# Attention block: one transpose of all sixteen maxima columns of a group, and a stacked operand laid out side by head

## The chip, the cores and the metric

One Trainium2 chip, one of its cores. The metric is the time of one execution on the device in microseconds (us). Five engines work side by side and wait for each other through semaphores: TensorE (PE in the rows; its weight loads are PEld), VectorE (DVE), ScalarE (ACT), GpSimd (POOL) and SyncE (SP), which here only starts transfers. ACT starts some transfers too (ACTq in the rows). Hereafter a difference under 0.2%, or 1.6 us, counts as none: that is about what repeated timings of this kernel can tell.

## The reference, cut to what matters

A block with adaptive layer norms: attention and a gated feed-forward part, for 8 sequences of 512 tokens and 256 features, 16 heads of 16 dimensions. The change touches only the attention's softmax.

```python
    q = jnp.concatenate([q_c, q_r], axis=-1)
    scale = 1.0 / np.sqrt(2 * HEAD_DIM)
    scores = jnp.einsum('bqhd,bkhd->bhqk', q, k) * scale
    attn = jax.nn.softmax(scores, axis=-1)
    out = jnp.einsum('bhqk,bkhd->bqhd', attn, v_c).reshape(b, s, HEADS * HEAD_DIM)
    return out @ w_out
```

Each head's query and key have 32 dimensions: 16 of its own and 16 rotary ones that all heads share. The softmax needs, for each head and query, the maximum over the 512 keys.

## The kernel before, in words

**Two stages.** The first does attention for all 8 sequences in one software pipeline, written out in full; the second does the feed-forward part in a loop over sequences. The change is in the first. A *body* of the first stage has 16 *steps* (`STEPS`). There are 9 bodies: a lead-in (`FIRST`, no scores yet), then one for each sequence. The function `body` of each engine goes through the steps; `TASKS` (line 189) says which extra piece of work goes to which step, and that table sets the order of all engines.

**Groups.** The 16 heads come in 4 groups of 4 (`J = 4`, `NG = 4`); tokens come in 4 tiles of 128 (`TT = 4`). A step handles one group and one tile of 128 keys. For each group there is a stacked operand `stack[g]`, which holds queries (side 0) and keys (side 1) of four heads: 48 partitions of rotary rows, 48 of content rows (high and low parts of the numbers, for precision), and one more row, `MROW`. In that row the query side holds minus the maximum of each query, and the key side ones, so that a product over 97 rows gives a score less its maximum.

**A step on PE** (lines 579 to 630) is eight products of 512 columns, in turns a *max tile* (`max_tile`, line 608: queries by keys, to find the maxima of a group that is 6 steps ahead, `LEAD`) and a *score tile* (`score_tile`, line 616: keys by queries, with the maximum already subtracted). Before the third score tile come the step's tasks and then `prob_v` (line 526), eight products that are probabilities times values. The max tiles of one group take 4 steps.

**The maxima.** For each max tile DVE takes the maximum over the keys (`reduce_max`, line 957) and writes one column of `maxima[g % 2]`, a tile of 128 queries by 4 token tiles by 4 heads. When all 16 columns of a group are there, the task `maxT` comes: PE turns the columns into rows by four transposes, one for each token tile, 128x4 each (line 561), ACT copies the 4x512 result out of PSUM with its sign turned into `neg_max` (line 785), waits for its own result, and starts a transfer of 8 KB into row `MROW` of `stack[g]` (line 787). The first score tile of the group waits for it (`max_loaded`, line 613). `maxT` is in steps 2, 6 and 10 for groups 1 to 3, and in step 14 for group 0 of the next sequence; the scores of those groups begin in steps 4, 8, 12 and in step 0 of the next body.

**Who else writes the stacked operand.** SP starts the transfers of the content rows (`load_stack`, line 335, six of 128 KB a group, pieces of 2 KB) and, once, those of the ones (`load_ones`, line 361). POOL copies the rotary rows to the four heads of a group (`copy_rope`, line 1084), ACT does half of the first of these (line 727). POOL's queue in a body: `copy_rope` of group 3 in step 1, then both `h_lo_parts` (line 1061), which the products of the task `kvrope` in step 3 wait for (`h_lo_done`, line 541); later `copy_rope` of groups 0, 1 and 2 of the next sequence.

**Banks.** PSUM has three banks for max tiles and three for score tiles; a fourth tile waits for the reader of the first (`max_free`, `exp_done`). ACT's exponentials (line 754) read the score tiles.

Of the kernel before, what the change touches and what calls it, by code (L numbers as in the profile page):

```python
# [30 lines left out]
def adaln_block(nc, x_in, first_in, wmod, wq_in, wb_in, w1t, w3t, w2t, trig_in, hada_in, out):  # L31
    f32 = mybir.dt.float32
# [39 lines left out]
    with ctx:  # L72
# [22 lines left out]
        v_new = sb("v_new", [P, TT, D])  # L95
        maxima = [sb(f"maxima{i}", [P, TT, J]) for i in range(2)]
        neg_max = sb("neg_max", [J, S], f32r)
        pv_sb = sb("pv_sb", [P, S])
# [18 lines left out]
        def layer(*tensors):  # L117
# [6 lines left out]
        *stack, probs, parts, v_ones = layer(  # L124
            *((f"stack{g}", [P, J, 2, S], f32r) for g in range(NG)), ("probs", [P, 2, J, S], f32),
            ("parts", [P, DT, 4, S], f32r), ("v_ones", [P, TT, HEADS, HD, 2], f32))
# [180 lines left out]
        def content_part(g, part, side):  # L307

            which = ((Q_HI, K_HI), (Q_HI, K_LO), (Q_LO, K_HI))[part][side]
            return (stack[g][CONTENT_AT + part:CONTENT_AT + 3 * HD:3, :, side, :],  # L310
                    parts[J * HD * (g % 2):J * HD * (g % 2 + 1), g // 2, which, :])

        max_row = lambda g: stack[g][MROW:MROW + 1, :, 0, :]
        TRANSPOSE_AT = 4
# [7 lines left out]
        def _(sp):  # L322
# [36 lines left out]
            def load_ones(g):  # L359

                sp.dma_start(stack[g][MROW:MROW + 1, :, 1, :].bitcast(f32),
                             v_ones[0:1, :, :, :, :].rearrange("p t h d o -> p (t h d o)")).then_inc(ones_set, 16)
# [94 lines left out]
        def _(pe):  # L457
# [73 lines left out]
            def task(k, name):  # L531
# [20 lines left out]
                elif name[0] == "v":  # L552
                    for i in range(2):
                        tokens = slice((2 * n + i) * P, (2 * n + i + 1) * P)
                        last = product(ps[:, bank, i * D:(i + 1) * D],
                                       [(kv[:, tokens], wb_hi[:, 1, :]), (kv[:, tokens], wb_lo[:, 1, :])], 2)
                elif name[:4] == "maxT":
                    nb = k.b + 1 if n == 0 else k.b
                    wait(pe, max_free, TILES * nb + J * TT * (n + 1))
                    for t in range(TT):  # L560
                        last = nc.tensor.transpose(ps[0:J, bank, t * P:(t + 1) * P], maxima[n % 2][:, t, :], ident)  # L561
                elif name[:2] == "fw":
                    pe.wait_ge(hada_sb, 16)
                    pe.wait_ge(w_loaded[2], 16)
                    last = nc.tensor.matmul(ps[:, bank, :], hada[:, :], w2_raw[:, :, :].rearrange("p t d -> p (t d)")[:, n * S:(n + 1) * S],  # L565
                                            start=True, stop=True)
                else:
                    wait(pe, attn_lo_done, DT * k.b)
                    last = project_out(bank, n)
                last.then_inc(misc_full, 1)  # L570

            def body(k):
# [6 lines left out]
                for s in range(STEPS):  # L579
# [18 lines left out]
                    def max_tile(j):  # L598
# [4 lines left out]
                        if k.kinds == FIRST and (mg, qt, j) == (0, 0, J // 2):  # L603
# [3 lines left out]
                        wait(pe, max_free, tile + (1 - max_ago[at]))  # L607
                        nc.tensor.matmul(ps[:, MAXB + max_turn[at], :], stack[mg][0:MROW, j, 0, qt * P:(qt + 1) * P],  # L608
                                         stack[mg][0:MROW, j, 1, :], start=True, stop=True).then_inc(max_full, 1)

                    def score_tile(j):
                        if kt == 0 and j == 0:
                            wait(pe, max_loaded, 16 * (NG * k.b + g + 1))
                        at = J * s + j
                        wait(pe, exp_done, TILES * k.b + (at + 1 - sc_ago[at]))
                        nc.tensor.matmul(ps[:, SCB + sc_turn[at], :], stack[g][0:MROW + 1, j, 1, kt * P:(kt + 1) * P],  # L616
                                         stack[g][0:MROW + 1, j, 0, :], start=True, stop=True).then_inc(sc_full, 1)

# [65 lines left out]
        def _(act):  # L684
# [26 lines left out]
            def body(k):  # L711
                for s in range(STEPS):
# [12 lines left out]
                    if k.kinds == FIRST and s == 10:  # L725
                        act.wait_ge(rope_staged, STAGED)
                        nc.scalar.copy(stack[0][0:3 * HD, J // 2:J, :, :],
                                       rope_rows.bitcast(f32).rearrange("p (o a) s -> p o a s", o=1)
                                       .to_broadcast([3 * HD, J // 2, 2, S])).then_inc(rope_half, 1)
                    for j in range(J):  # L730
# [25 lines left out]
            def read_task(k, name):  # L756
# [24 lines left out]
                elif name[:4] == "maxT":  # L781
                    nb = k.b + 1 if n == 0 else k.b
                    wait(act, max_loaded, 16 * (NG * nb + n))
                    wait(act, misc_full, k.used(name) + 1)
                    nc.scalar.activation(neg_max[:, :], ps[0:J, bank, :], ACT.Copy, scale=-1.0).then_inc(neg_ready, 1)
                    wait(act, neg_ready, NG * nb + n + 1)
# [44 lines left out]
        def _(dve):  # L831
# [122 lines left out]
            def reduce_max(n, mg, qt, j):  # L954
                at = J * (TT * mg + qt) + j
                wait(dve, max_full, TILES * n + at + 1)
                nc.vector.tensor_reduce(out=maxima[mg % 2][:, qt, j:j + 1], in_=ps[:, MAXB + max_turn[at], :],  # L957
                                        axis=AX.X, op=ALU.max).then_inc(max_free, 1)
# [76 lines left out]
        def _(pool):  # L1035
# [43 lines left out]
            def copy_rope(n, g, before, heads=J):  # L1079

                wait(pool, rope_staged, STAGED * (n + 1))
                if before:
                    wait(pool, sc_full, TILES * (n - 1) + J * TT * (g + 1))
                nc.gpsimd.tensor_copy(stack[g][0:3 * HD, 0:heads, :, :],  # L1084
                                      rope_rows.bitcast(f32).rearrange("p (o a) s -> p o a s", o=1).to_broadcast([3 * HD, heads, 2, S])).then_inc(rope_copied[g], 1)

# [139 lines left out]
```

## Time and profile before

| | |
|---|---|
| median of 3 runs | 818.55 us (818.08 to 819.27) |
| the profiled execution | 818.84 us, of which the span from first to last instruction is 816.9 us |
| granted TensorE clock, mean | 0.984 |
| PE busy | 795.7 us, 97% |
| DVE / ACT / POOL busy | 515.7 / 456.1 / 386.3 us |

The profile's rows come from one execution. A row of a timeline has its start in us from the start of the span, its length in us, engine, line, operation, what it writes and reads, and how many instructions are merged in it; in brackets the idle time of the engine before it, and what ended it. Matmuls overlap in the rows, so what one costs PE is the distance from its start to the start of the next. The granted clock is a share of the full 2.4 GHz. The first stage ends at about 530 us.

### The profile page before, as it was taken

What the parts mean: (1) busy time and instruction counts of PE and PEld (TensorE: products, weight loads), DVE (VectorE), ACT (ScalarE), POOL (GpSimd) and SP (SyncE); (2) the same over time, 40 slices, a digit from 0 to 9 for tenths busy, and PEclk for the clock granted to TensorE, in tenths of its full rate; (3) what the DMA queues carried; (4) which work ended last, traced back from release to release, by engine and by line L of the source; (5) the groups of instructions that cost most, each with busy time, mean ns of one, the idle gap of its engine ahead of it and who ended that gap; (6) DMA issues with size and microseconds to landing.
All of it is one profiled execution on the core that took longest, in us unless ns stands there. A gap on an engine that the chain in (4) does not pass through costs nothing.

```text
span 816.9 us, 12521 instructions
## 1 busy us (share of the span) xinstructions
PE 795.7 (97%) x4324; PEld 547.8 (67%) x4324; DVE 515.7 (63%) x926; ACT 456.1 (56%) x854; POOL 386.3 (47%) x299
## 2 busy tenths in 40 slices
PE   5899999999999999999999999999999999999997
PEld 4465555655655655655655654479898898988987
DVE  2878878778778778778778776663534334343342
ACT  3256777677677677676677687752424234241331
POOL 4283556556556656556556651554333414234111
PEclk9769999999999999999999999999999999999999
DMA  5422322322322422421422424010110000001010
GB/s 185 130 66 82 95 66 95 106 63 86 106 62 87 106 62 88 106 67 56 106 62 62 106 61 176 22 27 8 33 33 0 32 0 32 30 3 32 0 33 26
DMA packets 44113, 53.00 MB, mean 65 GB/s; under 512 B 13896, under 2 KB 25416, under 8 KB 44064
## 3 DMA queue, kind: packets, MB, share of 16 engines
q1 hardware_dynamic: 43552, 51.75, 21.8%
q10 hardware_dynamic: 512, 0.62, 0.3%
q8 instruction: 27, 0.44, 0.3%
q14 instruction: 22, 0.18, 0.1%
HBM read 16.39 MB, written 4.47 MB: 26 GB/s over the span
## 4 chain that ended last, share of the span: by engine, by line
PE 91%; DVE 4%; POOL 1%; DMA 1%; ACT 1%; SPq 1%; issue 0%; POOLq 0%; ACTq 0%; DVEq 0%
PE ps L500 29%; PE ps L616 17%; PE ps L608 15%; PE ps L526 15%; PE ps L676 11%; PE ps L506 2%; PE ps L561 2%; DVE maxima L957 1%; DMA wmod_sb<-wmod 1%; DVE rope_s L969 1%; DVE trig L968 1%; DVE kv L971 1%; ACT probs L754 1%; DMA stack<-parts 0%; PE ps L565 0%
## 5 line engine op out<-in xcount | busy, mean ns | idle before, releaser
L957 DVE TENSOR_REDUCE maxima<-ps 128x1 f32<-128x512 f32 x512 | 319.6, 681 | 85.6 <-PE ps L608 85.3
L754 ACT ACTIVATE probs<-ps 128x512 f32<-128x512 f32 x512 | 272.0, 608 | 107.6 <-PE ps L616 107.5
L616 PE MATMUL ps<-stack 97*128 97x512 f32 x512 | 216.6, 427 | 1.1 <-ACT probs L754 1.1
L608 PE MATMUL ps<-stack 96*128 96x512 f32 x512 | 209.9, 417 | 3.5 <-DVE maxima L957 1.9
L616 PEld LDWEIGHTS ps<-stack 97*128 97x128 f32 x512 | 97.1, 191 | 129.3 <-ACT probs L754 65.7
L526 PE MATMUL ps<-probs,v_ones 128*32 128x512 f32 x1024 | 136.4, 605 | 0.0
L804 ACT ACTIVATE silu_sb<-ps 128x512 f32<-128x512 f32 x64 | 38.2, 597 | 162.0 <-PE ps L500 161.9
L1084 POOL CAST stack<-rope_rows 48x4096 fp32r<-48x4096 f32 (+1 forms) x32 | 113.1, 3544 | 23.7 <-DMA rope_rows<-r_hi 23.2
L608 PEld LDWEIGHTS ps<-stack 96*128 96x128 f32 x512 | 100.2, 197 | 29.0 <-DVE maxima L957 10.5
L1006 DVE TENSOR_TENSOR hid<-ps,silu_sb 128x512 f32<-128x512 f32 x64 | 44.2, 690 | 97.4 <-PE ps L500 90.3
L1061 POOL TENSOR_TENSOR h_lo<-h_raw,h_hi 128x512 fp32r<-128x512 f32 x32 | 40.9, 1286 | 88.1 <-ACT h_hi L699 87.8
L500 PE MATMUL ps<-h_hi,w_hi 128*128 128x512 f32 x256 | 80.9, 397 | 0.0
L500 PE MATMUL ps<-h_hi,w_lo 128*128 128x512 f32 x256 | 80.4, 395 | 0.0
L500 PE MATMUL ps<-h_lo,w_hi 128*128 128x512 f32 x256 | 80.2, 394 | 0.0
L676 PE MATMUL ps<-w_lo,hid_hi 128*128 128x256 f32 x256 | 72.4, 283 | 0.0
L676 PE MATMUL ps<-w_hi,hid_lo 128*128 128x256 f32 x256 | 72.4, 283 | 0.0
L676 PE MATMUL ps<-w_hi,hid_hi 128*128 128x256 f32 x256 | 72.4, 283 | 0.0
L1174 POOL TENSOR_TENSOR x<-x,h_raw 128x256 f32 (+1 forms) x32 | 22.5, 736 | 77.2 <-DVE h_raw L1031 77.2
L500 PEld LDWEIGHTS ps<-h_lo,w_hi 128*128 128x128 f32 x256 | 48.3, 188 | 11.3
L500 PEld LDWEIGHTS ps<-h_hi,w_lo 128*128 128x128 f32 x256 | 48.2, 188 | 11.2
L500 PEld LDWEIGHTS ps<-h_hi,w_hi 128*128 128x128 f32 x256 | 47.1, 189 | 10.6 <-issue 0.8
L1031 DVE TENSOR_TENSOR h_raw<-ps,gate_now 128x256 f32<-128x256 f32 x32 | 11.5, 418 | 67.5 <-PE ps L676 67.5
(114 smaller groups left out, 996.2 us busy)
## 6 DMA issues: line engine op xcount, KB each, us to landing
stack<-parts SPq DMA_DIRECT2D x190, 128.0 KB, 2.8
x<-x_in SPq DMA_DIRECT2D x8, 512.0 KB, 4.2
attn<-pv_sb SPq DMA_DIRECT2D x32, 128.0 KB
inv<-inv_dram SPq DMA_DIRECT2D x16, 256.0 KB
out<-x SPq DMA_DIRECT2D x7, 512.0 KB, 3.1
gate_now<-gates_dram SPq DMA_DIRECT2D x16, 128.0 KB, 3.7
wmod_sb<-wmod SPq DMA_DIRECT2D x1, 1024.0 KB, 10.0
w_raw<-w2t SPq DMA_DIRECT2D x1, 1024.0 KB, 5.8
```

Source lines behind the costliest of these rows:

```text
L500: last = nc.tensor.matmul(dst, a, b, start=start and i == 0, stop=i == n_terms - 1)
L526: last = nc.tensor.matmul(ps[2 * HD * j:2 * HD * (j + 1), PVB, :], v_ones[:, pt, J * pg + j, :, :].rearrange("p d o -> p (d o)"), probs[:, ...
L608: nc.tensor.matmul(ps[:, MAXB + max_turn[at], :], stack[mg][0:MROW, j, 0, qt * P:(qt + 1) * P], stack[mg][0:MROW, j, 1, :], start=True, st ...
L616: nc.tensor.matmul(ps[:, SCB + sc_turn[at], :], stack[g][0:MROW + 1, j, 1, kt * P:(kt + 1) * P], stack[g][0:MROW + 1, j, 0, :], start=True ...
L676: last = nc.tensor.matmul(ps[:, OB + t, 0:D], h[:, m, rows], w[:, m, :], start=m == 0 and i == 0, stop=m == HT - 1 and i == 2)
L754: nc.scalar.activation(probs[:, s % 2, j, :], ps[:, SCB + sc_turn[J * s + j], :], ACT.Exp, scale=SCALE).then_inc(exp_done, 1)
L804: nc.scalar.activation(silu_sb[:, m % 2, :], ps[:, GB + m % 2, :], ACT.Silu).then_inc(silu_done, 1)
L957: nc.vector.tensor_reduce(out=maxima[mg % 2][:, qt, j:j + 1], in_=ps[:, MAXB + max_turn[at], :], axis=AX.X, op=ALU.max).then_inc(max_free, 1)
L1006: nc.vector.tensor_tensor(hid[:, m % 2, :], ps[:, UB + m % 2, :], silu_sb[:, m % 2, :], ALU.mult).then_inc(hid_done, 1)
L1061: nc.gpsimd.tensor_tensor(h_lo[:, i, :], h_raw[:, i, :], h_hi[:, i, :].bitcast(f32), ALU.subtract).then_inc(h_lo_done, 1)
L1084: nc.gpsimd.tensor_copy(stack[g][0:3 * HD, 0:heads, :, :], rope_rows.bitcast(f32).rearrange("p (o a) s -> p o a s", o=1).to_broadcast([3 * ...
L1174: nc.gpsimd.tensor_tensor(here, here, y_gated[:, t, :], ALU.add).then_inc(res_done, 1)
```

## The change

- `stack[g]` is laid out side, head, token instead of head, side, token. All readers and writers are re-indexed accordingly; every product reads the same numbers in the same shapes.
- `maxima` becomes 128x16 with the column at `TT * j + qt` (head by head). One transpose of 128x16 gives 16x128 in the place of four of 128x4 giving 4x512.
- ACT's copy to `neg_max` is 16x128 instead of 4x512. The row `MROW` of the query side is now 8 KB in one piece (four heads of 512), and the transfer writes it in 16 pieces of 512 bytes, from 16 partitions, in place of 4 pieces of 2 KB from 4.
- The ones are written in 16 pieces of 512 bytes as well; the rotary copies have the side as outer and the head as inner index.

```diff
@@ -93,8 +93,8 @@
         v_new = sb("v_new", [P, TT, D])
-        maxima = [sb(f"maxima{i}", [P, TT, J]) for i in range(2)]
-        neg_max = sb("neg_max", [J, S], f32r)
+        maxima = [sb(f"maxima{i}", [P, J * TT]) for i in range(2)]
+        neg_max = sb("neg_max", [J * TT, P], f32r)
         pv_sb = sb("pv_sb", [P, S])
@@ -122,7 +122,7 @@
         *stack, probs, parts, v_ones = layer(
-            *((f"stack{g}", [P, J, 2, S], f32r) for g in range(NG)), ("probs", [P, 2, J, S], f32),
+            *((f"stack{g}", [P, 2, J, S], f32r) for g in range(NG)), ("probs", [P, 2, J, S], f32),
             ("parts", [P, DT, 4, S], f32r), ("v_ones", [P, TT, HEADS, HD, 2], f32))
@@ -307,10 +307,10 @@
             which = ((Q_HI, K_HI), (Q_HI, K_LO), (Q_LO, K_HI))[part][side]
-            return (stack[g][CONTENT_AT + part:CONTENT_AT + 3 * HD:3, :, side, :],
+            return (stack[g][CONTENT_AT + part:CONTENT_AT + 3 * HD:3, side, :, :],
                     parts[J * HD * (g % 2):J * HD * (g % 2 + 1), g // 2, which, :])
-        max_row = lambda g: stack[g][MROW:MROW + 1, :, 0, :]
+        max_row = lambda g: stack[g][MROW:MROW + 1, 0, :, :].rearrange("o j (t q) -> o (j t) q", q=P)
         TRANSPOSE_AT = 4
@@ -358,7 +358,7 @@
-                sp.dma_start(stack[g][MROW:MROW + 1, :, 1, :].bitcast(f32),
+                sp.dma_start(stack[g][MROW:MROW + 1, 1, :, :].bitcast(f32),
                              v_ones[0:1, :, :, :, :].rearrange("p t h d o -> p (t h d o)")).then_inc(ones_set, 16)
@@ -557,8 +557,7 @@
                     wait(pe, max_free, TILES * nb + J * TT * (n + 1))
-                    for t in range(TT):
-                        last = nc.tensor.transpose(ps[0:J, bank, t * P:(t + 1) * P], maxima[n % 2][:, t, :], ident)
+                    last = nc.tensor.transpose(ps[0:J * TT, bank, 0:P], maxima[n % 2][:, :], ident)
                 elif name[:2] == "fw":
@@ -605,16 +604,16 @@
                         wait(pe, max_free, tile + (1 - max_ago[at]))
-                        nc.tensor.matmul(ps[:, MAXB + max_turn[at], :], stack[mg][0:MROW, j, 0, qt * P:(qt + 1) * P],
-                                         stack[mg][0:MROW, j, 1, :], start=True, stop=True).then_inc(max_full, 1)
+                        nc.tensor.matmul(ps[:, MAXB + max_turn[at], :], stack[mg][0:MROW, 0, j, qt * P:(qt + 1) * P],
+                                         stack[mg][0:MROW, 1, j, :], start=True, stop=True).then_inc(max_full, 1)
...
                         wait(pe, exp_done, TILES * k.b + (at + 1 - sc_ago[at]))
-                        nc.tensor.matmul(ps[:, SCB + sc_turn[at], :], stack[g][0:MROW + 1, j, 1, kt * P:(kt + 1) * P],
-                                         stack[g][0:MROW + 1, j, 0, :], start=True, stop=True).then_inc(sc_full, 1)
+                        nc.tensor.matmul(ps[:, SCB + sc_turn[at], :], stack[g][0:MROW + 1, 1, j, kt * P:(kt + 1) * P],
+                                         stack[g][0:MROW + 1, 0, j, :], start=True, stop=True).then_inc(sc_full, 1)
@@ -724,9 +723,9 @@
                         act.wait_ge(rope_staged, STAGED)
-                        nc.scalar.copy(stack[0][0:3 * HD, J // 2:J, :, :],
-                                       rope_rows.bitcast(f32).rearrange("p (o a) s -> p o a s", o=1)
-                                       .to_broadcast([3 * HD, J // 2, 2, S])).then_inc(rope_half, 1)
+                        nc.scalar.copy(stack[0][0:3 * HD, :, J // 2:J, :],
+                                       rope_rows.bitcast(f32).rearrange("p a (o s) -> p a o s", o=1)
+                                       .to_broadcast([3 * HD, 2, J // 2, S])).then_inc(rope_half, 1)
                     for j in range(J):
@@ -782,7 +781,7 @@
                     wait(act, misc_full, k.used(name) + 1)
-                    nc.scalar.activation(neg_max[:, :], ps[0:J, bank, :], ACT.Copy, scale=-1.0).then_inc(neg_ready, 1)
+                    nc.scalar.activation(neg_max[:, :], ps[0:J * TT, bank, 0:P], ACT.Copy, scale=-1.0).then_inc(neg_ready, 1)
                     wait(act, neg_ready, NG * nb + n + 1)
@@ -954,7 +953,7 @@
                 wait(dve, max_full, TILES * n + at + 1)
-                nc.vector.tensor_reduce(out=maxima[mg % 2][:, qt, j:j + 1], in_=ps[:, MAXB + max_turn[at], :],
+                nc.vector.tensor_reduce(out=maxima[mg % 2][:, TT * j + qt:TT * j + qt + 1], in_=ps[:, MAXB + max_turn[at], :],
                                         axis=AX.X, op=ALU.max).then_inc(max_free, 1)
@@ -1081,8 +1080,8 @@
                     wait(pool, sc_full, TILES * (n - 1) + J * TT * (g + 1))
-                nc.gpsimd.tensor_copy(stack[g][0:3 * HD, 0:heads, :, :],
-                                      rope_rows.bitcast(f32).rearrange("p (o a) s -> p o a s", o=1).to_broadcast([3 * HD, heads, 2, S])).then_inc(rope_copied[g], 1)
+                nc.gpsimd.tensor_copy(stack[g][0:3 * HD, :, 0:heads, :],
+                                      rope_rows.bitcast(f32).rearrange("p a (o s) -> p a o s", o=1).to_broadcast([3 * HD, 2, heads, S])).then_inc(rope_copied[g], 1)
```

Nothing changes its place in any engine's order. On PE, step 14 of the first sequence's body, in the kernel before (`first` holds the identity; the shapes are those written):

```order
L616 MATMUL ps<-stack 128x512
L608 MATMUL ps<-stack 128x512
L561 MATMUL ps<-first,maxima 4x128 x4
L526 MATMUL ps<-probs,v_ones 32x512 x4
L616 MATMUL ps<-stack 128x512
```

and the same place after the change, where the lines of code have moved up by one:

```order
L615 MATMUL ps<-stack 128x512
L607 MATMUL ps<-stack 128x512
L560 MATMUL ps<-first,maxima 16x128
L526 MATMUL ps<-probs,v_ones 32x512 x4
L615 MATMUL ps<-stack 128x512
```

The four are one; the products around it keep their places. On ACT, step 2 of that body, before:

```order
L699 CAST h_hi<-h_raw 128x512
L754 ACTIVATE probs<-ps 128x512 x2
L785 ACTIVATE neg_max<-ps 4x512
L787 DMA stack<-neg_max 1x4x512
L754 ACTIVATE probs<-ps 128x512 x4
```

and after:

```order
L698 CAST h_hi<-h_raw 128x512
L753 ACTIVATE probs<-ps 128x512 x2
L784 ACTIVATE neg_max<-ps 16x128
L786 DMA stack<-neg_max 1x16x128
L753 ACTIVATE probs<-ps 128x512 x4
```

Only the shapes of the copy and of the transfer differ. The transfers of content rows have the shape 16x4x512 in both.

## Rows read from the trace of the kernel before

**Rows 1.** The page, parts 1 and 4: busy time by engine, and the chain that ended last

```profile
PE 795.7 (97%) x4324; PEld 547.8 (67%) x4324; DVE 515.7 (63%) x926; ACT 456.1 (56%) x854; POOL 386.3 (47%) x299
...
PE 91%; DVE 4%; POOL 1%; DMA 1%; ACT 1%; SPq 1%; issue 0%; POOLq 0%; ACTq 0%; DVEq 0%
PE ps L500 29%; PE ps L616 17%; PE ps L608 15%; PE ps L526 15%; PE ps L676 11%; PE ps L506 2%; PE ps L561 2%; DVE maxima L957 1%; DMA wmod_sb<-wmod 1%; DVE rope_s L969 1%; DVE trig L968 1%; DVE kv L971 1%; ACT probs L754 1%; DMA stack<-parts 0%; PE ps L565 0%
```

**Rows 2.** PE's waits: line waited for, us in total, times, longest us

```profile
PE ps L464 <- DMA wmod_sb<-wmod: 8.2, 1, 8.2
PE ps L608 <- DVE maxima L957: 1.9, 8, 0.7
...
PE ps L616 <- ACT probs L754: 1.1, 5, 0.3
```

**Rows 3.** Timeline of PE, steps 14 and 15 of one body and step 0 of the next

```profile
224.22 0.40 PE L608 MATMUL ps<-stack 96*128 96x512 f32 x1
224.46 0.60 PE L561 MATMUL ps<-first,maxima 128*4 128x128 f32 x4
224.99 1.06 PE L526 MATMUL ps<-probs,v_ones 128*32 128x512 f32 x8
...
227.74 0.40 PE L608 MATMUL ps<-stack 96*128 96x512 f32 x1
228.07 1.06 PE L526 MATMUL ps<-probs,v_ones 128*32 128x512 f32 x8
...
230.12 0.40 PE L616 MATMUL ps<-stack 97*128 97x512 f32 x1
```

**Rows 4.** The transposes of line 561: duration ns min/median/max, first and last start us

```profile
L561 PE MATMUL ps<-first,maxima x128: 269/272/421, 44.2 to 511.0; 128*4 128x128 f32 x128
```

**Rows 5.** The chain in order of time: start us, us, what

```profile
44.41 0.85 PE ps L561 x4
...
224.62 0.44 PE ps L561 x4
```

**Rows 6.** Timeline of DVE and of ACT around the same step 14

```profile
226.76 2.48 DVE L957 TENSOR_REDUCE maxima<-ps 128x1 f32<-128x512 f32 x4 [1.03 <-PE ps L608]
...
223.02 2.06 ACT L754 ACTIVATE probs<-ps 128x512 f32<-128x512 f32 x4 [0.51 <-PE ps L616]
225.16 0.59 ACT L785 ACTIVATE neg_max<-ps 4x512 fp32r<-4x512 f32 x1
225.78 0.58 ACTq L787 DMA_DIRECT2D stack<-neg_max  x1
226.52 2.06 ACT L754 ACTIVATE probs<-ps 128x512 f32<-128x512 f32 x4 [0.78 <-PE ps L616]
```

**Rows 7.** Timeline of all engines at the end of the lead-in

```profile
45.73 4.38 DVE L957 TENSOR_REDUCE maxima<-ps 128x1 f32<-128x512 f32 x7 [0.38 <-PE ps L608]
45.91 1.17 ACTq L787 DMA_DIRECT2D stack<-neg_max  x1
...
47.91 0.32 PEld L616 LDWEIGHTS ps<-stack 97*128 97x128 f32 x1
```

**Rows 8.** Groups by line and shape: busy us, mean ns, idle before

```profile
L785 ACT ACTIVATE neg_max<-ps 4x512 fp32r<-4x512 f32 x32 | 18.6, 581 | 3.5 <-PE ps L561 2.3
...
L686 ACT ACTIVATE silu_ct<-first 128x16 f32<-128x16 f32 x1 | 0.2, 216 | 1.3 <-DMA first<-first_in 1.3
```

**Rows 9.** Timeline of POOL and of PE, steps 1 to 3 of a body

```profile
233.52 3.60 POOL L1084 CAST stack<-rope_rows 48x4096 fp32r<-48x4096 f32 x1
237.08 2.60 POOL L1061 TENSOR_TENSOR h_lo<-h_raw,h_hi 128x512 fp32r<-128x512 f32 x2
...
241.59 0.63 PE L500 MATMUL ps<-h_hi,wkr_hi 128*128 128x512 f32 x2
```

**Rows 10.** What writes the stacked operand: duration ns min/median/max, first and last start us

```profile
L1084 POOL CAST stack<-rope_rows x32: 1886/3598/3602, 27.8 to 478.2; 48x4096 fp32r<-48x4096 f32 x31, 48x2048 fp32r<-48x2048 f32 x1
...
L727 ACT CAST stack<-rope_rows x1: 1905/1905/1905, 29.1 to 29.1; 48x2048 fp32r<-48x2048 f32 x1
```

**Rows 11.** Stretches: us, busy us (instructions) of PE, PEld, DVE, ACT, POOL, then granted clock, DMA share, GB/s

```profile
44.00:48.00 4.00, 4.00 (x11) 2.11 (x10) 3.62 (x7) 1.47 (x2) 3.92 (x4) 0.50 0.51 109
48.00:52.00 4.00, 4.00 (x12) 3.22 (x13) 2.81 (x6) 2.33 (x5) 4.00 (x5) 0.50 0.00 0
52.00:54.00 2.00, 2.00 (x6) 1.50 (x6) 1.68 (x3) 2.00 (x6) 2.00 (x2) 0.59 0.00 0
54.00:56.00 2.00, 2.00 (x15) 0.94 (x14) 0.97 (x2) 1.35 (x3) 2.00 (x1) 1.00 0.00 0
```

## The prediction

> **What bounds the kernel now.** I read the busy shares first, then the chain that ended last. PE is busy 97% of the span and holds 91% of the chain; no other engine passes 63% [rows 1]. The transposes of line 561, which the change cuts, have 2% of the chain to themselves. Next come PE's waits: over the whole execution it stood 1.9 us for DVE's maxima and 1.1 us for ACT's exponentials, and the largest wait, 8.2 us, is for the first weights, before anything that is changed here [rows 2]. So in the first stage an instruction taken off PE is time taken off the kernel, as long as DVE, ACT, POOL and the transfers keep up with a PE that comes a little sooner. The rest of the working is the price of one transpose and then that condition, checked engine by engine.
>
> **Transposes, at full clock.** In step 14 of a body the last max tile ahead of the transposes starts at 224.46 less 0.24, the four transposes at 224.46, and the next products at 224.99. In step 15, which has no task, the last max tile starts at 227.74 and the next products at 228.07 [rows 3]. From max tile to the next products is thus 0.77 us with four transposes and 0.33 us without: 0.44 us for four, 0.11 us each. The chain says the same, 0.44 us for the four [rows 5]. There are 128 transposes [rows 4], so 32 groups of four; one group lies in the lead-in, and 31 run at full clock. Three of four go: 3 x 0.11 = 0.33 us a group, 31 x 0.33 = 10.2 us.
>
> What the one that is left costs is not in the trace, since its stationary operand has 16 columns instead of 4. At the cheap end it costs nothing, and all 0.44 us go: 31 x 0.44 = 13.6 us. At the dear end it costs what a record of one of them shows from start to end, 0.27 us [rows 4], and 0.17 us go: 31 x 0.17 = 5.3 us. I take 0.11 us, the spacing inside the four, because the moving operand is the same 128 columns of the identity, and the ends of overlapping matmuls are not what PE pays. The Trainium skill, TensorE: Matmul & The Clock Gate (Back-to-back issue gap), gives 128 moving columns a spacing of about 56 ns at full clock; an estimate by it would be 31 x 3 x 0.056 = 5.2 us for this term. The trace does not agree, it shows 110 ns for these 4-byte transposes, and the measurement decides.
>
> **The group in the lead-in.** Here the granted clock is 0.50 [rows 11], that is 1.2 GHz, and the four cost 0.85 us on the chain [rows 5], so three are 0.64 us. But the max tiles behind them are paced by DVE, which had only been idle 0.38 us before its next seven maxima [rows 7]. PE can give back no more than DVE lets it: about 0.4 us.
>
> **ACT's copy and its transfer.** The copy goes from 512 elements a partition to 128. Rows stand at 581 ns for 512 and 216 ns for 16 [rows 8]; on the line between them 128 cost 216 + 112 x 365/496 = 298 ns, 0.28 us less. Nothing is gained by it: ACT waits 0.78 us for PE right behind the transfer it starts [rows 6]. The bounds are 0 and 0.36 us saved per copy, hidden either way. The transfer has 16 pieces of 512 bytes instead of 4 of 2 KB. In the lead-in the weights of the first score tile were let go 2.0 us after ACT started it (45.91 to 47.91) [rows 7]. The tightest place in a body is step 14: started at 225.78 [rows 6], landed by 227.8, and wanted by the first score tile of the next body at 230.12 [rows 3]: 2.3 us to spare. Then PE comes 0.33 us sooner, but the transfer also starts 0.33 us sooner by the transposes and 0.28 us by the copy, so 2.6 us are to spare. Groups 1 to 3 have a longer step with a task between, so more. I cost it at nothing; the cover is those 2.6 us.
>
> **The new layout.** Products read the same 512 or 128 neighbouring numbers; the content transfers keep their shape. The rotary copies on POOL write the same 4096 elements, but read runs of 512 in the place of 1024. No row shows the new form; the row for the old one is 3.6 us [rows 10]. I take no difference, and the bounds are nothing and, as something far off, twice as long (priced below). In the lead-in the two half copies are 1.9 us each, one of them ACT's at 29.1 [rows 10]; neither a gain nor a loss of up to 1 us can be excluded there. The ones are written once, for nothing.
>
> **What is late next.** A step with a transpose shrinks by 0.33 us. DVE starts its four maxima after an idle time of 1.03 us, which becomes 0.70; ACT's 0.78 us stays or grows, its copy being shorter [rows 6]. The products behind the transposes also need the exponential of the step before. Four exponentials take 2.06 us from 223.02, the needed one is the second, done by 224.1, and the products start at 224.99, then at 224.66 [rows 3, 6]: it holds with half a microsecond. Starting a transfer from 16 partitions may hold ACT longer than the 0.58 us it does, but ACT has 0.78 us.
>
> **Sum.** 10.2 + 0.4 = 10.6 us. Against the profiled execution's 818.84 us (span 816.9) that is 808.2; against the median of the runs, 818.55, which is 0.3 us lower, it is 807.9. I say 808.0.
>
> **The rivals.**
> First, *slower: POOL is late.* The copy of the rotary rows for group 3 starts at 233.52 and both low parts of h end at 239.68; the products of `kvrope` start at 241.59 [rows 9]: 1.9 us to spare, 1.6 after the change. If runs of 512 make POOL's copy twice as long, 3.6 us more, PE waits 2.0 us in each of seven bodies, 14.0 us, and the time is 808.0 + 14.0 = 822. It begins to cost from a copy 45% longer and eats the whole gain at 3.1 us more (1.6 + 10.6/7), 87%. For it speaks only that the new form isn't in the trace; against it, that the number of elements is unchanged and the half copy of 2048 costs half as much, 1.9 us, so elements set the price [rows 10]. Chance 0.04.
>
> Second, *no difference: the maxima row is late.* If the 16 short pieces take some 4 us more than the 2.0 of before, the score tiles at the start of a body wait 1.4 us, those of the other groups somewhat less, and 7 bodies at 1.4 us or a little more give back the 10 us: about 818. Against it: 8 KB is tiny either way. The Trainium skill, DMA: Bandwidth & Descriptors (Where the ~2 µs actually goes), puts most of such a transfer in the confirmation of the last byte, which would not grow with the pieces; the 2.0 us of the row agree. Chance 0.03.
>
> Third, *half the gain.* Part of the 0.44 us may not belong to the number of transposes but to going into them and out; or the single one shows its weight load. With the dear end of above it is 5.3 + 0.4 = 5.7 us, 812.9. Against it speaks the spacing of 0.11 us within the four. The spacing that the Trainium skill gives (TensorE: Matmul & The Clock Gate, Back-to-back issue gap) would end at nearly the same place, as an estimate: 5.2 + 0.4 less, 813. Chance 0.10.
>
> Fourth, *the clock.* PE is at half clock until some 53.5 us, and the level rises in the stretch from 52 to 54 [rows 11]. What PE did before is changed slightly. If the rise comes 4 us later or earlier, half of that, 2 us, is lost or won: 810 or 806. Chance 0.05, inside the range.
>
> **How the numbers follow.** The forecast has 0.78. Its own spread is the opening's 1 us either way and some 0.05 us on each group's 0.33 (1.6 us). The range, 805.6 to 812.5, takes that in, the clock case, and most of the way to half the gain; the cheap end of a free transpose, 818.6 less 14.0 = 804.6, is left out with the first two rivals. Faster by over 0.2%: forecast, third and fourth, 0.93. Within 0.2%: 0.03. Slower: 0.04.
>
> **What would show it.** Right: 32 transposes in place of 128; in step 14 some 0.44 us from the last max tile to the next products, in place of 0.77; the copy at about 0.3 us; DVE idle about 0.7 us before its maxima there; PE's waits for maxima and exponentials near 3 us in all; a body 1.3 us shorter; the second stage as long as before. Wrong: rotary copies well above 3.6 us and a wait of `kvrope` for POOL; PE waiting for the maxima row; a distance of 0.6 us or more around the one transpose.

## The result and the profile after

| | before | after |
|---|---|---|
| median | 818.91 us (818.08 to 819.38, 4 runs) | 808.32 us (807.12 to 810.97, 4 runs) |
| ratio | | 0.9884, 95% interval 0.9861 to 0.9908 |
| profiled execution: time, span | 818.84, 816.9 us | 808.26, 806.4 us |
| granted clock, mean | 0.984 | 0.987 |

A repetition with the same kernel gave 807.53 us and the ratio 0.9871 (0.9854 to 0.9888). The forecast was 808.0, a ratio of 0.987.

The page of the changed kernel, parts 1 and 4, answers to [rows 1]:

```profile
PE 783.2 (97%) x4228; PEld 538.8 (67%) x4228; DVE 518.0 (64%) x926; ACT 443.9 (55%) x854; POOL 385.1 (48%) x299
...
PE 90%; DVE 4%; DMA 2%; POOL 1%; ACT 1%; SPq 1%; issue 1%; POOLq 0%; DVEq 0%; ACTq 0%
PE ps L500 29%; PE ps L615 17%; PE ps L607 15%; PE ps L526 15%; PE ps L675 11%; PE ps L506 2%; DVE maxima L956 1%; DMA wmod_sb<-wmod 1%; DMA w_raw<-w2t 1%; DVE rope_s L968 1%; DVE trig L967 1%; DVE kv L970 1%; DMA stack<-parts 0%; PE ps L564 0%; PE ps L560 0%
```

PE has 96 instructions fewer and is as full as before; the transposes have left the head of the chain, and a load of weights (`w2t`) has come in. PE's waits, as in [rows 2]:

```profile
PE ps L464 <- DMA wmod_sb<-wmod: 8.7, 1, 8.7
PE ps L607 <- DVE maxima L956: 1.9, 8, 0.7
...
PE ps L615 <- ACT probs L753: 1.1, 5, 0.2
...
PE ps L564 <- DMA w_raw<-w2t: 0.3, 1, 0.3
```

The two waits in the middle are to the tenth what they were. PE's timeline in the same step 14 as in [rows 3]:

```profile
219.82 0.40 PE L607 MATMUL ps<-stack 96*128 96x512 f32 x1
220.06 0.27 PE L560 MATMUL ps<-first,maxima 128*16 128x128 f32 x1
220.26 1.06 PE L526 MATMUL ps<-probs,v_ones 128*32 128x512 f32 x8
...
223.34 1.06 PE L526 MATMUL ps<-probs,v_ones 128*32 128x512 f32 x8
```

From the last max tile to the next products it is 0.44 us, where it was 0.77. DVE and ACT there, against [rows 6]:

```profile
222.03 2.48 DVE L956 TENSOR_REDUCE maxima<-ps 128x1 f32<-128x512 f32 x4 [0.70 <-PE ps L607]
...
218.60 2.06 ACT L753 ACTIVATE probs<-ps 128x512 f32<-128x512 f32 x4 [0.51 <-PE ps L615]
220.53 0.25 ACT L784 ACTIVATE neg_max<-ps 16x128 fp32r<-16x128 f32 x1
220.81 0.51 ACTq L786 DMA_DIRECT2D stack<-neg_max  x1
221.80 2.07 ACT L753 ACTIVATE probs<-ps 128x512 f32<-128x512 f32 x4 [1.02 <-PE ps L615]
```

**Where the time went.** The span is 10.5 us shorter. I split it at two places in PE's timeline: the transposes of group 1 of the first sequence, which start at

```profile
57.52 0.60 PE L561 MATMUL ps<-first,maxima 128*4 128x128 f32 x4
...
510.72 0.60 PE L561 MATMUL ps<-first,maxima 128*4 128x128 f32 x4
```

before, where the second row is the last group's, and after the change at

```profile
56.69 0.27 PE L560 MATMUL ps<-first,maxima 128*16 128x128 f32 x1
...
500.60 0.27 PE L560 MATMUL ps<-first,maxima 128*16 128x128 f32 x1
```

Up to the first place 0.83 us are gone, between them 9.29, behind them 0.38 (306.18 to 305.80), of which 0.33 are the last group's own. To see where the middle changed, I take the start of the first product of `prob_v` (line 526 before and after) in each step. A step's figure is its distance from that of the step before; a step's transposes, which stand ahead of its `prob_v`, are in it. Each figure is from one profiled execution, and the last two columns are means over the steps named, in sequences 1 to 6:

```
                     step 14  step 7,    a whole body     steps 2,6,10,14   step 3
                     (of 3)   last body  (of 3)           mean of 24        mean of 6
before               3.51     4.13       61.14            3.51              4.47
after                3.19     4.50       59.87            3.18              4.47
four, new layout     3.52     4.15       61.14            3.51              4.47
two wide             3.29     4.40       60.27            3.29              4.45
four wide            3.51     4.12       61.17            3.52              4.47
one, old layout      3.18     5.71       67.78            3.19              6.62
row later            3.18     4.44       59.85            3.19              4.46
long copy            3.18     4.75       60.33            3.19              4.77
POOL's copy twice    3.18     4.63       63.31            3.18              7.24
rounded product      3.13     4.50       59.57            3.14              4.47
```

(Sequences and steps are counted from 0; "of 3" is sequence 3, its body taken from `prob_v` of step 0 to that of the next body's step 0; the last body is that of sequence 7.) Each step with a transpose is 0.33 us shorter and no other step moves, save one: step 7 of the last body takes 0.37 us more, because PE reaches the first product with the weights `w2t` before their load has landed.

### The profile page after: what moved, and what is told of

Its sections match the earlier page's. It is cut to its first block, busy times and chain, and to the rows that moved or that the text cites. A ratio compares the mean times of both kernels' runs of the same rounds, so it can differ in the third digit from the quotient of the medians.

```text
span 806.4 us, 12329 instructions
## 1 busy us (share of the span) xinstructions
PE 783.2 (97%) x4228; PEld 538.8 (67%) x4228; DVE 518.0 (64%) x926; ACT 443.9 (55%) x854; POOL 385.1 (48%) x299
## 3 DMA queue, kind: packets, MB, share of 16 engines
HBM read 16.39 MB, written 4.47 MB: 26 GB/s over the span
## 4 chain that ended last, share of the span: by engine, by line
PE 90%; DVE 4%; DMA 2%; POOL 1%; ACT 1%; SPq 1%; issue 1%; POOLq 0%; DVEq 0%; ACTq 0%
PE ps L500 29%; PE ps L615 17%; PE ps L607 15%; PE ps L526 15%; PE ps L675 11%; PE ps L506 2%; DVE maxima L956 1%; DMA wmod_sb<-wmod 1%; DMA w_raw<-w2t 1%; DVE rope_s L968 1%; DVE trig L967 1%; DVE kv L970 1%; DMA stack<-parts 0%; PE ps L564 0%; PE ps L560 0%
## 5 line engine op out<-in xcount | busy, mean ns | idle before, releaser
L500 PEld LDWEIGHTS ps<-h_lo,w_hi 128*128 128x128 f32 x256 | 48.3, 188 | 11.3
L500 PEld LDWEIGHTS ps<-h_hi,w_hi 128*128 128x128 f32 x256 | 47.1, 189 | 10.6 <-issue 0.8
```

The costliest lines, as they stand in the source:

```text
L500: last = nc.tensor.matmul(dst, a, b, start=start and i == 0, stop=i == n_terms - 1)
```

## The experiments

**The layout alone.** Four transposes of 4 columns, the copy of 4x512 and four pieces of 2 KB, on the new layout:

```diff
-                    last = nc.tensor.transpose(ps[0:J * TT, bank, 0:P], maxima[n % 2][:, :], ident)
+                    for t in range(TT):
+                        last = nc.tensor.transpose(ps[0:J, bank, t * P:(t + 1) * P], maxima[n % 2][:, t, :], ident)
```

> The new layout of the stacked operand alone, with four transposes of 4 columns, the copy of 4x512 and four pieces of 2 KB, written to one run of 8 KB. Theory (all of the gain is in PE's transposes): as before, 818.9 us, 817.5 to 820.5. Rival (the layout takes part in the gain, by POOL's copies or the transfers): under 816. Rival (the layout costs something that the transposes hide): over 821.

Measured: 817.96 us against 817.81, ratio 0.9999 (0.9988 to 1.001). The layout is worth nothing and costs nothing. POOL's copies, which now read runs of 512, take in the changed kernel

```profile
L1083 POOL CAST stack<-rope_rows x32: 1883/3597/3606, 28.3 to 468.3; 48x4096 fp32r<-48x4096 f32 x31, 48x2048 fp32r<-48x2048 f32 x1
```

as long as before [rows 10].

**One transpose on the old layout.** With the old layout the four heads' pieces of the row `MROW` lie apart, so here each head's piece has a transfer of its own, from four partitions:

```diff
-                    nc.scalar.dma_start(max_row(n).bitcast(f32), neg_max[:, :].bitcast(f32)).then_inc(max_loaded, 16)
+                    for j in range(J):
+                        nc.scalar.dma_start(stack[n][MROW:MROW + 1, j, 0, :].rearrange("o (t q) -> o t q", q=P).bitcast(f32),
+                                            neg_max[TT * j:TT * (j + 1), :].bitcast(f32)).then_inc(max_loaded, 16)
```

> One transpose of 16 columns with the layout of before; the maxima row then goes in four transfers of 2 KB, one a head, all started by ACT. Theory (PE's three transposes are the gain, the layout is only what lets one transfer do): PE's distance from the last max tile to the next products is 0.44 us as after the change, but ACT is held about 3 x 0.5 = 1.5 us longer a group, less 0.33 us by the shorter copy, where it had 0.66 to 0.78 us idle. So ACT's exponentials come 0.3 to 0.7 us late in each of 31 groups and 9 to 20 us of waits for ACT on PE or its weight loads come in: between 812 and 828 us. Rival (the layout itself is worth nothing and banks absorb ACT's delay): 808.3, as after the change.

Measured: 870.47 us, ratio 1.0642 (1.0618 to 1.0666), far outside of both. The steps with a transpose are short (3.19 us), but the steps behind them are 1.3 to 2.2 us longer. ACT's and PE's timelines show how:

```profile
225.65 2.46 ACTq L787 DMA_DIRECT2D stack<-neg_max  x4
228.16 2.07 ACT L753 ACTIVATE probs<-ps 128x512 f32<-128x512 f32 x4 [2.54 <-PE ps L615]
...
228.81 0.50 PE L615 MATMUL ps<-stack 97*128 97x512 f32 x1 [1.04 <-ACT probs L753]
```

ACT can do nothing for 2.46 us while it starts the four transfers, its exponentials come 1.5 us late, and PE stands. The idle time in the row of the exponentials is 2.54 us, and all of it but 0.08 us is the starting of transfers, which the rows don't count as busy. That is how [rows 6] have to be read too: of the 0.78 us in front of the exponentials at 226.52, the transfer's start takes 0.58 (225.78 to 226.36) and only 0.16 us are to spare. In the prediction and in this expectation I took it for 0.78.

The waits cost more than their length. PE's waits for ACT's exponentials are 43.3 us in 35 times, but the kernel is 62 us slower than the changed one. PE waited 1.71 us for ACT until 261.04 and 1.56 us until 278.97; behind the first the granted clock stays at 1.00, behind the second it falls to 0.50, that is 1.2 GHz:

```profile
278.00:280.00 2.00, 1.03 (x6) 0.92 (x6) 0.97 (x3) 1.68 (x4) 1.81 (x1) 1.00 0.57 192
280.00:282.00 2.00, 2.00 (x11) 0.64 (x10) 0.77 (x2) 0.86 (x2) 1.79 (x1) 0.66 0.59 201
282.00:284.00 2.00, 2.00 (x6) 1.54 (x6) 1.05 (x2) 1.20 (x2) 0.69 (x1) 0.50 0.05 11
```

(us, then busy time and count of PE, PEld, DVE, ACT, POOL, then the granted clock, the transfers' share and GB/s.) From 60 us on PE waited 31 times for 1.0 us or more in the first stage; eight of these waits were followed by such a fall, seven times for some 3 us and once for 7. What else is in the 62 us is left open.

**Two, and four, transposes of 16 columns.** In place of one, into unread parts of the bank:

```diff
-                    last = nc.tensor.transpose(ps[0:J * TT, bank, 0:P], maxima[n % 2][:, :], ident)
+                    for i in range(2):
+                        last = nc.tensor.transpose(ps[0:J * TT, bank, i * P:(i + 1) * P], maxima[n % 2][:, :], ident)
```

> After the change, with a second transpose of the same 16 columns into an unread part of the bank. Theory (0.11 us for each transpose, nothing for going in and out): 31 x 0.11 + up to 0.2 in the lead-in = 3.5 us more than after the change, 811.8 us, and 0.55 us from the last max tile to the next products. Rival (part of the cost is fixed and one more is nearly free): under 809.5.

> After the change, with four transposes of the same 16 columns instead of one, into unread parts of the bank; copy, transfer and layout as after the change. Theory (the count of transposes is all, ACT's shorter copy and the row in short pieces are worth nothing): back at 818.9 us, 818 to 820, with 0.77 us from the last max tile to the next products. Rival (ACT's 0.33 us shorter copy carries part of the gain): 812 to 816.

Measured: with two 809.3 us, ratio 0.9898 (0.9884 to 0.9913); with four 817.36 us, ratio 1.0 (0.9989 to 1.0011). Four are back where the kernel was, though the copy is short, and take 0.77 us from the last max tile to the next products: the short copy alone gives nothing. With two the median is 2.5 us under the expected 811.8 and under the bound that I had set for the rival. The table decides: the steps with two transposes take 3.29 us, 0.11 more than with one, in every group. The opening can have hidden it in the median. It differs between executions of one kernel (the transposes of group 1 start at 56.69 in one of the changed kernel and at 55.97 in the other), and in the profiled execution with two transposes they start at 53.97, 2.7 us earlier than in the first of these, and the span is 806.5 us against 806.4. From there to the last group it takes 446.66 us where the changed kernel takes 443.91: 2.75 us more. 30 groups at 0.11 would be 3.3; the steps 3 are 0.02 us shorter in this version, and step 7 of the last body 0.10. That the medians differ by less for the opening's sake is argued from single executions, not shown.

**The same kernel again.**

> The changed kernel unchanged, again. The ratio to before was 0.9884 (0.9861 to 0.9908) with few runs; the theory wants 1 - 10.6/818.5 = 0.987. Two transposes gave 0.9898, so if each costs 0.11 us a group this one has to come out at 0.9855 to 0.987. If it comes out at 0.989 or more, the second transpose was nearly free, or the opening of the runs hides it.

Measured: 807.53 us, ratio 0.9871 (0.9854 to 0.9888), just above the upper end of what was expected (0.987), and 1.8 us under the version with two transposes, 2.2 us by the ratios.

**A longer copy.** The copy goes over all 512 columns of the bank, three quarters unread (`neg_max` is widened to hold them, and the transfer takes its first 128 columns); one transpose:

```diff
-                    nc.scalar.activation(neg_max[:, :], ps[0:J * TT, bank, 0:P], ACT.Copy, scale=-1.0).then_inc(neg_ready, 1)
+                    nc.scalar.activation(neg_max[:, :], ps[0:J * TT, bank, :], ACT.Copy, scale=-1.0).then_inc(neg_ready, 1)
```

> The changed kernel, with ACT's copy made over 512 elements a partition again (three quarters of it unread), so 0.33 us longer, and one transpose. Behind the transfer's start ACT has 0.48 us to spare in step 14 and 0.05 us in step 2. Theory (a score tile has 0.4 us more to spare, since three banks lie between, so the shorter copy is worth nothing): as the changed kernel, within 1 us. Rival (the copy has to be short for PE's gain to show): up to 31 x 0.3 = 9 us more, with waits for ACT on PE.

Measured: 811.61 us, ratio 0.9922 (0.9909 to 0.9935), that is 4.1 us more than the changed kernel's 807.53 beside it. My theory falls, and the rival holds in part. The copy takes 0.57 us as before the change, the transpose steps stay at 3.19 us, and step 3 takes 4.77 in place of 4.47. ACT and PE around the transposes of step 2:

```profile
234.42 0.57 ACT L784 ACTIVATE neg_max<-ps 16x512 fp32r<-16x512 f32 x1
235.02 0.51 ACTq L786 DMA_DIRECT2D stack<-neg_max  x1
235.58 1.08 ACT L753 ACTIVATE probs<-ps 128x512 f32<-128x512 f32 x2 [0.59 <-PE ps L615]
...
235.84 0.39 PE L607 MATMUL ps<-stack 96*128 96x512 f32 x1
236.23 0.19 PEld L615 LDWEIGHTS ps<-stack 97*128 97x128 f32 x1 [0.42 <-ACT probs L753]
236.23 0.50 PE L615 MATMUL ps<-stack 97*128 97x512 f32 x1
```

ACT has only 0.05 us left between starting the transfer and the exponentials, so the longer copy makes them late. The weights of PE's next score tile wait for them, and the tile comes 0.39 us behind the tile before it. In the changed kernel, where the exponentials start at 235.23, it is 0.23:

```profile
235.82 0.39 PE L607 MATMUL ps<-stack 96*128 96x512 f32 x1
236.05 0.39 PE L615 MATMUL ps<-stack 97*128 97x512 f32 x1
```

Step 7 behind step 6 loses about 0.2 us in the same way; in sequences 1 to 6 the steps 11 and 15 lose nothing; in steps 10 and 14 of the changed kernel ACT has some 0.5 us left. That is 0.5 us in each of these six bodies and some 1.3 us in the last. Of the last, 0.5 us are in step 8, where PE waits for the maxima row, which starts later behind a longer copy:

```profile
495.21 0.50 PE L615 MATMUL ps<-stack 97*128 97x512 f32 x1 [0.26 <-DMA stack<-neg_max]
```

Beside four transposes the copy's length makes no difference (818 us with the long one on the new layout, 817.4 with the short one, and the same steps): there PE comes 0.33 us later.

**The row later.** ACT starts the transfer some exponentials later, by a list that is counted down behind each of them:

```diff
-                    wait(act, neg_ready, NG * nb + n + 1)
-                    nc.scalar.dma_start(max_row(n).bitcast(f32), neg_max[:, :].bitcast(f32)).then_inc(max_loaded, 16)
+                    pending.append([4, nb, n])
```

> The changed kernel, with ACT starting the transfer of the maxima row four exponentials later, 3.1 us. Theory (the row has 2.3 to 2.6 us to spare at the start of a body, about 0.5 us more where the step between has the task v0, over 3.5 us elsewhere): the first score tile of group 0 waits 0.5 to 0.8 us in 7 bodies, that of group 2 up to 0.3 us: 4 to 8 us more than the changed kernel, and waits for the transfer on PE. If short pieces land much sooner than thought: no change. If the row had no slack at all: 3.1 us in each of 31 groups, about 90 us more.

Measured: 810.79 us, ratio 0.9924 (0.9902 to 0.9946), 3.3 us more than the changed kernel. In the profile the delay is 2.4 us and not 3.1, since ACT starts the transfer while its last exponential still runs, and at the place that I had called the tightest nothing is lost:

```profile
221.57 0.51 ACTq L759 DMA_DIRECT2D stack<-neg_max  x1
...
223.74 0.39 PE L615 MATMUL ps<-stack 97*128 97x512 f32 x1
```

The tile wanted it 2.17 us after its start and did not wait. So the row has at least 2.4 us to spare there, near the 2.6 of the prediction. The waits that I had expected for group 0 don't come. In sequences 1, 4 and 5 the weights of group 2's first score tile wait 0.4 to 0.5 us for the row, and step 8 takes 0.2 to 0.3 us more, as expected there. Most is lost at a place that I had not looked at, the last body, where matrices of 1 MB are being loaded:

```profile
487.20 0.51 ACTq L759 DMA_DIRECT2D stack<-neg_max  x1
...
492.43 0.50 PE L615 MATMUL ps<-stack 97*128 97x512 f32 x1 [1.52 <-DMA stack<-neg_max]
```

```profile
488.00:490.00 2.00, 2.00 (x11) 0.46 (x10) 0.51 (x1) 0.60 (x1) 0.00 (x0) 1.00 1.02 395
490.00:492.00 2.00, 0.91 (x4) 0.38 (x2) 1.29 (x2) 1.08 (x2) 0.00 (x0) 1.00 0.95 385
492.00:494.00 2.00, 1.57 (x5) 1.30 (x6) 0.69 (x1) 0.95 (x2) 0.00 (x0) 0.75 0.14 55
494.00:496.00 2.00, 2.00 (x7) 0.37 (x9) 0.69 (x1) 0.46 (x2) 0.00 (x0) 0.50 0.00 0
```

The transfers' share is 1.02 and 0.95 (next to last column), and the 8 KB need 5.2 us. In the changed kernel, too, this row is the slowest and takes 5.1 us, but there its transfer starts as soon as the copy is made (486.69, 0.29 us behind the copy's start); here it starts 2.2 us behind the copy's start. PE waits 1.52 us, the clock goes to 0.50, and step 8 takes 6.97 us instead of 3.95, 3.0 us more. This place had next to nothing to spare before the delay: in the kernel before, and in the second execution of the changed kernel, the tile's weights already waited 0.2 us for this row.

**POOL's copy longer.** The rotary rows of group 3 are written once more, for one head or for all four:

```diff
+                if g == NG - 1:
+                    nc.gpsimd.tensor_copy(stack[g][0:3 * HD, :, 0:4, :],
+                                          rope_rows.bitcast(f32).rearrange("p a (o s) -> p a o s", o=1).to_broadcast([3 * HD, 2, 4, S])).then_inc(extra_done, 1)
+                    wait(pool, extra_done, n + 1)
```

> The changed kernel, with POOL writing the rotary rows of one head of group 3 once more before its copy of all four, about 1 us more on POOL ahead of the low parts of h. Theory (1.6 us to spare before the products of kvrope): as the changed kernel, within 1 us. Rival (POOL already sets the pace somewhere, as after any change of its copy): 3 us or more above it.

> The changed kernel, with POOL's copy of group 3 made twice, 3.6 us more, the price of the rival in the prediction. Theory: PE waits 3.6 - 1.6 = 2.0 us for POOL's low parts of h in 7 bodies, 14 us, so 821 to 823, by more if the clock falls in these waits. If something else covers it: under 812.

Measured: 808.0 us for one head, ratio 0.9879 (0.9864 to 0.9894), no difference to the changed kernel; 827.64 us for four, ratio 1.0125 (1.0103 to 1.0147). The waits are as priced, a little under 2.0 us each:

```profile
PE ps L501 <- POOL h_lo L1061: 16.0, 8, 2.1
...
246.74 1.19 PE L501 MATMUL ps<-h_hi,wkr_hi 128*128 128x512 f32 x2 [1.98 <-POOL h_lo L1061]
```

One of the eight lies in the lead-in and is there in every version (1.7 us in the changed kernel), so seven cost some 14.3 us. But the kernel is 20 us slower than the changed one. The rest fits the clock, which fell behind six of these seven waits, for some 3 us each time. One of them, in the stretch with the wait and the one behind it:

```profile
244.00:246.00 2.00, 0.76 (x4) 0.33 (x2) 1.88 (x4) 1.91 (x4) 2.00 (x3) 1.00 0.56 141
246.00:248.00 2.00, 1.26 (x3) 1.09 (x4) 0.00 (x0) 0.00 (x0) 1.83 (x2) 0.60 0.16 31
248.00:250.00 2.00, 2.00 (x8) 0.93 (x11) 0.25 (x1) 0.27 (x1) 0.00 (x0) 0.55 0.26 100
```

**The transpose as a product of rounded numbers.** `maxima` and a copy of the identity get the rounded type of the score operands, and the transpose is an ordinary product. That rounds the maxima a step sooner than before; a shift common to numerator and denominator of the softmax cancels.

```diff
-                    last = nc.tensor.transpose(ps[0:J * TT, bank, 0:P], maxima[n % 2][:, :], ident)
+                    last = nc.tensor.matmul(ps[0:J * TT, bank, 0:P], maxima[n % 2][:, :], ident_r[:, :], start=True, stop=True)
```

> The changed kernel, with the one transpose made by an ordinary product of rounded numbers (the type that the score products have) with a rounded identity, instead of a 4-byte transpose. The maxima are then rounded before they are turned instead of after. Theory (128 columns of this type cost what half of 256 columns cost, 0.06 us, and a 4-byte transpose goes twice, 0.11 us): 31 x 0.05 = 1.6 us less than the changed kernel, and 0.39 us from the last max tile to the next products in place of 0.44. Rival (0.11 us is a floor for any such short product): no difference.

Measured: 806.03 us, ratio 0.985 (0.9831 to 0.9869), 1.5 us less than the changed kernel beside it. That difference is under the 1.6 us that count here; the steps show it: 3.14 us in place of 3.18 in the mean of 24. That a 4-byte transpose goes twice, as the expectation has it, is not shown; what is shown is that it costs 0.11 us and the rounded product 0.06 to 0.07.

**Both, and the load of `w2t` earlier.** The load is started ahead of `part_pv` of group 0 in the last body.

> The transpose as an ordinary product of rounded numbers, and the load of the third weight matrix started ahead of the transfers that split the first group's sums in the last body, so that the task fw0 doesn't wait for it. Theory: step 7 of the last body takes 4.1 us in place of 4.5, 0.4 us less than with the product alone: 805.6 us, ratio 0.9845; both together are the fastest version here. Rival: the early load delays the sums' transfers and nothing is won.

Measured: 804.52 us, ratio 0.9848 (0.9835 to 0.9862), the lowest median of all versions; but the ratio is that of the product alone (0.985), so the times don't show the early load's gain, and it rests on the steps of one execution each. Step 7 of the last body takes 3.92 us, as the other steps with such a task, but step 8 takes 4.14 instead of 3.92, so 0.36 us are won and not all of the 0.58.

## Why the prediction was right, and where it was not

**One transpose costs 0.11 us.** Right: 0.44 us from the last max tile to the next products, as the sum had it, and 3.51 to 3.18 us for the step. The two ends of that estimate, a free transpose and 0.27 us, are both out. Of the third rival nothing is left: two transposes cost 0.11 us more than one. The Trainium skill's 56 ns for 128 columns (TensorE: Matmul & The Clock Gate, Back-to-back issue gap) is its figure for an isolated product; for a stream of weight loads and products, which the four transposes are, the same section gives about 81 ns. Neither holds for these 4-byte transposes; here the trace shows 110 ns. The product of rounded numbers is 0.04 to 0.05 us cheaper a group, so 0.06 to 0.07 us, and comes near the smaller figure.

**The sum.** 10.2 us were forecast for 31 groups. The middle stretch gave 9.29 us in 30 groups, where 9.9 were due: 0.4 us went to the load of `w2t`. That is what is late next, and the prediction did not name it. The rest of the gap is a group that gave 0.325 us rather than 0.33, and 0.1 us that the steps don't settle. The lead-in's group gave 0.46 us, where 0.4 were forecast: the last products ahead of it start 0.49 us later than before (41.84 against 41.35, since the first weights landed later in this run), the first score tile behind it 0.03 us (48.35 against 48.32). Then the clock rose sooner:

```profile
48.00:52.00 4.00, 4.00 (x13) 3.22 (x14) 3.06 (x6) 1.91 (x4) 4.00 (x4) 0.59 0.00 0
52.00:54.00 2.00, 2.00 (x13) 1.15 (x15) 2.00 (x4) 2.00 (x6) 2.00 (x3) 1.00 0.00 0
```

where [rows 11] have 0.50 and 0.59. From 48.3 us to the second group's transposes PE won 0.86 us by it. That was the fourth rival, in size about half of what it allowed; whether the change brings it or the run is not settled, since the opening also varies among runs of one kernel.

**ACT's copy "at nothing, hidden either way".** This step failed. Its number was good (298 ns estimated, 249 measured), its cover was not. The 0.78 us of ACT's idle time in step 14 were 0.16 us and the start of a transfer, and step 14 does not stand for the others. In step 2 of the kernel before, where ACT also makes `h_hi`, the transfer's start ends at 240.31 and the exponentials begin at 240.36, 0.05 us later, and step 6 is as tight:

```profile
239.13 0.57 ACT L785 ACTIVATE neg_max<-ps 4x512 fp32r<-4x512 f32 x1
239.73 0.58 ACTq L787 DMA_DIRECT2D stack<-neg_max  x1
240.36 1.08 ACT L754 ACTIVATE probs<-ps 128x512 f32<-128x512 f32 x2 [0.66 <-PE ps L616]
```

With the copy as long as that, ACT cannot come 0.33 us sooner there together with PE. With the copy as long as before and one transpose, 4.1 of the 10.3 us are lost. With the copy short and four transposes nothing is won. The whole gain needs both, and the sum came out right because the change brings both, which is luck as far as this term goes; my sum would have given the same 10.6 us for the version with the long copy, and been wrong there by 4 us.

**The rivals with a price.** The maxima row: 2.6 us to spare, and 2.4 us were taken from it at that place without a wait. But "groups 1 to 3 have more" was wrong: the tightest place is group 2 of the last body, where a row needs 5 us instead of 2 and has next to nothing to spare. POOL: the new form costs what the old one did, and the priced 2.0 us a body came out at 1.98, but the time of 822 that I gave for it would have been 828, since most of these waits of 2 us also brought the clock down. DVE's idle time is 0.70 us, the number forecast.

## What to carry to other kernels

Where one engine is full, take the price of an instruction from the distance between starts with and without it, not from its record's length. Then look at every engine that feeds the full one, at each place where the instruction stands and not only at one, and take the starting of transfers out of its idle time before you call it cover. A shorter operation on an engine with time to spare is worth nothing by itself, and can still be what a saving elsewhere stands on.

## What the runs showed of the hardware

- ACT is held for some 0.5 to 0.6 us by each of these transfers that it starts, four in a row for 2.46 us (one in the lead-in took 1.17). 16 pieces of 512 bytes are not slower to start than 4 of 2 KB (0.51 against 0.58 us in the median), and land 2.3 us after the start in the median (1.8 to 5.1); the slowest runs beside loads of 1 MB.
- Single PE waits of 1.2 to 2 us were followed by a granted clock of 0.50 for some 3 us in three versions, but not each of them: six of the seven near 2.0 us with POOL's copy twice, eight of the 31 of 1.0 to 2.3 us with one transpose on the old layout (none of those near 1.0). In one version waits of 14 us in all went with a time 20 us longer.
- A 4-byte transpose's cost did not depend on 4 or 16 stationary columns: four take 0.44 us either way.
